# Attention of layers 2 and 3: the values of two query tiles in one run instead of two halves

**Profile.** How to read it: one execution, slowest core, us unless ns; L and a number is a source line. 1 busy time by engine, 2 the same in 40 slices (tenths; PEclk the granted TensorE clock), 3 DMA queues, 4 the chain that set the end, 5 groups by cost and what they waited for, 6 DMA issues and landing times. The chain is left out here.

```text
span 4681.9 us, 94470 instructions
## 1 busy us (share of the span) xinstructions
PE 4154.4 (89%) x31130; PEld 2711.8 (58%) x31130; DVE 2718.5 (58%) x9169; ACT 2642.3 (56%) x5899; POOL 284.5 (6%) x328
## 2 busy tenths in 40 slices
PE   6989899988964799997999999999659999999997
PEld 4555555555733566674565565655445565655655
DVE  5656566654445311115767767676677766677666
ACT  2767677772340233334757656576337756567664
POOL 1111111110040000000000000000120000000000
PEclk7999999998986799998999999999879999999998
DMA  2000000001000000000000000000000000000000
GB/s 70 2 2 2 2 2 2 2 2 46 1 0 0 1 0 0 0 0 23 6 7 6 7 7 6 6 6 6 1 6 6 6 7 8 7 6 6 6 7 19
DMA packets 22140, 35.10 MB, mean 7 GB/s; under 512 B 4313, under 2 KB 18530, under 8 KB 21218
## 3 DMA queue, kind: packets, MB, share of 16 engines
q1 hardware_dynamic: 21730, 29.94, 2.0%
HBM read 27.84 MB, written 2.10 MB: 6 GB/s over the span
## 5 line engine op out<-in xcount | busy, mean ns | idle before, releaser
L583 ACT COPY pT_L<-ps_t 128x512 f32<-128x512 f32 (+1 forms) x1280 | 646.1, 548 | 757.3 <-PE ps_t L379 757.1
L575 ACT ACTIVATE sc_L<-sc_L,low_L 128x128 f32<-128x128 f32 (+7 forms) x1024 | 798.9, 783 | 4.6 <-DVE low_L L482 4.6
L379 PE MATMUL ps_t<-ident,sc_L 128*128 128x128 f32 x4608 | 662.3, 280 | 32.2 <-DVE sc_L L492 22.1
L379 PEld LDWEIGHTS ps_t<-ident,sc_L 128*128 128x128 f32 x4608 | 510.3, 141 | 247.8 <-issue 193.2
L368 PE MATMUL ps_s<-kT_L,qT_L 64*128 64x512 f32 (+3 forms) x3072 | 640.6, 522 | 2.3 <-issue 1.7
L395 PE MATMUL ps_o<-pT_L,vv_L 128*64 128x256 f32 (+1 forms) x5120 | 609.2, 368 | 27.1 <-DVE oT_L L496 25.8
L395 PEld LDWEIGHTS ps_o<-pT_L,vv_L 128*64 128x64 f32 x5120 | 329.8, 136 | 354.8 <-issue 134.9
L492 DVE TENSOR_SCALAR sc_L<-sc_L,rinv_L 128x128 f32<-128x128 f32 (+7 forms) x1024 | 486.0, 517 | 18.3
L476 DVE TENSOR_SCALAR_CACHE_REDUCE sc_L<-ps_s 128x512 f32<-128x512 f32 x512 | 333.2, 688 | 177.3 <-PE ps_s L368 177.1
L1171 PEld LDWEIGHTS ps_o<-f_w,hid_F 128*128 128x128 f32 x3328 | 393.2, 192 | 64.6 <-issue 59.3
L368 PEld LDWEIGHTS ps_s<-kT_L,qT_L 64*128 64x128 f32 x3072 | 255.5, 187 | 286.1 <-issue 223.7
(11 more groups left out here) (330 smaller groups left out, 5280.4 us busy)
## 6 DMA issues: line engine op xcount, KB each, us to landing
wbuf_L<-in_wqkv SPq DMA_DIRECT2D x64, 192.0 KB, 2.3
f_w<-in_f_w SPq DMA_DIRECT2D x2, 2304.0 KB, 10.8
f_w<-in_f_w SPq DMA_DIRECT2D x2, 1024.0 KB, 7.0
out_x<-x SPq DMA_DIRECT2D x4, 512.0 KB, 3.2
wmod<-in_wmod SPq DMA_DIRECT2D x1, 1536.0 KB, 6.6
w_out<-in_w_out SPq DMA_DIRECT2D x2, 512.0 KB, 4.3
cos<-in_cos SPq DMA_DIRECT2D x1, 512.0 KB, 5.2
sin<-in_sin SPq DMA_DIRECT2D x1, 512.0 KB, 6.2
```

The source lines that it names most:

```text
L379: mm = nc.tensor.transpose(TURNED[c % 2][:, (q * H + h) * P:(q * H + h + 1) * P], t.sc[:, i % SLOTS, h, (k + q) * P:(k + q + 1) * P], t.id ...
L575: nc.scalar.activation(t.sc[:, i % SLOTS, h, 0:w], t.sc[:, i % SLOTS, h, 0:w], ACT.Exp, bias=t.low[:, r:r + 1], scale=-1.0, accum_out=t.rs ...
L583: nc.scalar.copy(t.pT[:, i // 2 % 2, k * H:(k + m) * H, (i % 2) * P:(i % 2 + 1) * P], TURNED[c % 2][:, 0:m * H * P].rearrange("p (j c) -> ...
```

**Old kernel.**

- time, median of 3 (lowest, highest): 4688.21 us (4686.8, 4688.65)
- profiled execution: its time, its span: 4683.7 us, 4681.9 us
- mean granted TensorE clock: 0.95 of full speed
- PE (TensorE matmul) busy: 4154.4 us, 89%
- DVE (VectorE) busy: 2718.5 us, 58%
- ACT (ScalarE) busy: 2642.3 us, 56%
- first and last matmul of the values (L395): 2166.1 and 4621.4 us

**Reference program.**

```python
score = jnp.einsum('bihd,bjhd->bijh', q, k) / D ** 0.5
masked_score = score * mask + 1e+30 * (mask - 1.0)     # causal
wmat = jax.nn.softmax(masked_score, axis=2)
out = jnp.einsum('bijh,bjhd->bihd', wmat, v).reshape(b, l, H * D)
return out @ W_out
```

**Patch.**

`values` loses its argument `part`: all its waits come first, then all key tiles, then the signal. It is called in odd steps only, with the same j as before.

```diff
-                def values(n, j, part, side):
+                def values(n, j, side):
                     K = 2 * j + 2
-                    if part == 0:
-                        pe.wait_ge(t.copied, n * NTC + (turns_of[2 * j + 1][-1] + 1 + CP0))
...
-                        pe.wait_ge(t.o_done, n * PAIRS + (j + O0))
-                    for k in range(K // 2 * part, K // 2 * (part + 1)):
+                    pe.wait_ge(t.copied, n * NTC + (turns_of[2 * j + 1][-1] + 1 + CP0))
...
+                    pe.wait_ge(t.o_done, n * PAIRS + (j + O0))
+                    for k in range(K):
...
-                    if part == 1:
-                        mm.then_inc(t.pv_done, 1)
+                    mm.then_inc(t.pv_done, 1)
...
-                        if s >= 2:
-                            values(n, (s - 2) // 2, s % 2, side)
-                        elif not first:
-                            values(n - 1, PAIRS - 1, s % 2, 1 - side)
+                        if s % 2 and s >= 3:
+                            values(n, (s - 3) // 2, side)
+                        elif s == 1 and not first:
+                            values(n - 1, PAIRS - 1, 1 - side)
...
-                    for part in range(2):
-                        values(n, PAIRS - 1, part, 1)
+                    values(n, PAIRS - 1, 1)
```

More of the change, by code:

```diff
@@ L381, in turn @@
                     mm.then_inc(t.tr_done, 1)
-                def values(n, j, part, side):
+                def values(n, j, side):
                     K = 2 * j + 2
-                    if part == 0:
-                        pe.wait_ge(t.copied, n * NTC + (turns_of[2 * j + 1][-1] + 1 + CP0))
[L387 to L390, removed]
-                        pe.wait_ge(t.o_done, n * PAIRS + (j + O0))
-                    for k in range(K // 2 * part, K // 2 * (part + 1)):
+                    pe.wait_ge(t.copied, n * NTC + (turns_of[2 * j + 1][-1] + 1 + CP0))
+                    if j == 0:
+                        await_unit_read(pe, n, 2)
+                    elif j == 2:
+                        await_unit_read(pe, n, 5)
+                    pe.wait_ge(t.o_done, n * PAIRS + (j + O0))
+                    for k in range(K):
                         q0 = 0 if k < K - 1 else P
```

**Estimate beforehand.** The prediction took TensorE to set the pace in layers 2 and 3. Savings of 37.6 and 25.8 us, sum 63.4 us, less 18 us for new waits gave 45 us off: 4643 us, with 8 in 10 between 4612 and 4690.

**Outcome.** Faster: a run takes 1.1% less time than it did.

| | before | after |
|---|---|---|
| time, median | 4688.21 us (5 runs, 4686.45 to 4691.42) | 4633.81 us (5 runs, 4632.28 to 4640.04) |
| ratio, 95% interval | | 0.9887 (0.9876 to 0.9899) |
| profiled execution: span | 4681.9 us | 4631.6 us |
| mean granted clock | 0.95 | 0.951 |
| PE busy | 4154.4 us, 89% | 4135.4 us, 89% |

The change takes 54.4 us off (1.1%); I had forecast 45 us off. From the first output projection of a batch to the next, every batch of layers 2 and 3 is 5.7 to 7.3 us shorter.

What follows compares the result with a forecast made beforehand.

Steps and rivals of the forecast that it cites:

- TensorE is the bound, and its stretches run back to back: Layers 2 and 3, where the change acts: TensorE sets the pace, 609.2 us busy with only 27.1 us idle before it.
- Merging saves one remainder of 0.147 us for each half that goes, 37.6 us: Values runs, 4 first halves in each of 64 groups: 0.147 us per stretch beyond its instructions, 256 x 0.147 = 37.6 us saved.
- The condition, that scores to turns costs no more than scores to values: Where a first half goes: merging saves a remainder of 0.147 us if scores to turns costs what scores to values did.
- The wait for the output copy goes, 25.8 us: Before the first half of values: its wait for VectorE's output copy, 25.8 us, goes, the copy being a step old in odd steps.
- New waits, 18 us: After row 3's scores, turns follow at once without values as cover: 18 us taken off over 256 places for new waits.
- The one wait I had named, the second chunk of row 4's scores behind VectorE: Row 4's second chunk needs row 3 taken out by VectorE, two pieces of 0.69 us, where 1.95 us of values covered it.
- The way to a slower kernel, a piece of 0.69 us exposed at two places: At two of each group's four removed places: 88 us lost against 63 us gained, 4713 us; slower by over 0.2%: chance 0.13.

**Why the prediction was right, and which of its steps missed.**

Main cause: TensorE sets the pace in these layers, and each run of values (the matmuls of softmax weights times v) costs it about 0.15 us beyond its matmuls. The change makes 248 runs fewer: in a steady group of layer 2, whose period fell from 33.67 to 32.96 us, the merging saves 0.61 us, and about 38 us of the 54.4 us in all. With both halves kept, but moved into one step, one ahead of its scores and one behind them, the kernel took 4675.7 us against 4633.8 us with one run there. The second part is the wait for VectorE's copy of the previous output. With that copy moved ahead of the row scaling in the kernel before, and nothing else, the kernel took 4660.3 us against 4685.9 us. The same reordering made to the changed kernel gave 4636.6 us, no gain, so the change contains it. The two parts, 38 and 26 us, add up to more than 54.4 us, because the change also moved other waits, at a net cost.

- **TensorE is the bound, and its stretches run back to back.** Right, but for short waits. What each TensorE stretch of a group gained or lost adds up to the whole change of its period, 33.67 to 32.96 us.
- **Merging saves one remainder of 0.147 us for each half that goes, 37.6 us.** Right in size: 0.15 or 0.16 us at all four places. The count was off by little: in each of the eight last groups of a batch the two halves of the last pair already stood together, so 248 go and not 256, and the term comes to 37.8 us. The remainder does not depend on what follows: 16 instructions of a first half took 1.88 us to turns, and 1.88 us to scores where the halves stood around the scores. The condition, that scores to turns costs no more than scores to values, held (1.05 against 1.12 us for row 3, the wait taken off, and within 0.01 us at the other three places). The Trainium skill, page "TensorEngine Tiling (Array Packing)", section Key Properties, says that a change of tiling mode drains TensorE. The scores are 64x128, the values 128x64 and the turns 128x128 in the rows, so a half that goes takes one change with it, and the remainder could be such a drain. The trace is in line with that, but no run here splits the values without a change of shape, so the drain as the cause is not shown. With the first half between turns (the transposes of the weights), where a run adds two changes, eight turns took 0.09 us more to the values than to a unit (the next group's projection), so the price is not the same for each.
- **The wait for the output copy goes, 25.8 us.** Right in the main: the idle time before the values went from 27.1 to 5.0 us. What is left is 0.62 us at each of the eight ends of a batch, where no odd step with turns and scores lies between.
- **New waits, 18 us.** This is the step that missed, in its parts though not in its sum. No row gave the 18 us. The one wait I had named, the second chunk of row 4's scores behind VectorE, came at 0.19 us a group, 12 us. I had not seen that two other waits would change place. The unit of step 5 now waits for VectorE to read the one ahead of it (0.44 us a group, 28 us), and the unit of step 6 no longer waits for ScalarE to read kT (0.57 us a group, 36 us). With the smaller differences in steps 5 to 7 and behind row 3 (0.31 more, 0.17 less) all waits but the output copy's come to 0.94 us more and 0.74 us less a group: 0.20 us, 13 us net, against the 18 us taken off. That the two are close is luck: larger waits than the one I had named cancelled.
- **The way to a slower kernel, a piece of 0.69 us exposed at two places.** It did not happen in this kernel. But the same whole runs put at the end of the even step took 4834.9 us, 149 us more than before: they waited 122.0 us for the output copy, and units waited 53.6 us for ScalarE to read kT. With the output copied out a step earlier they took 4695.6 us, still 62 us over the change. There, in step 6, the way from turns to unit was 1.38 us longer in each group, because ScalarE had to get past its two longest exponentials before it read kT; other waits were 0.84 us shorter. My argument looked at what each removed half had covered, not at what the enlarged run covers. The gain depends on that: the runs in steps 5 and 7 give ScalarE and VectorE the time that they need there.

What stays open: about 6 us between the two traces at the ends of batches, how the remainder of a run divides between entering and leaving it, and what in TensorE takes it.

**What to carry to other kernels.**

Where TensorE is the bound, read the cost of a stretch from start to start over several lengths: the part that does not grow with the length is what merging saves, here 0.15 us a run. Then ask of the place, as well as of the merging: a long run of matmuls is cover for the other engines. The same runs one step earlier cost 200 us more than one step later, and still 62 us more when VectorE's output copy moved with them. Two ways of removing one wait, here moving VectorE's copy ahead and starting TensorE's run later, don't add up.

**What the runs showed of the hardware that I had not expected.**

A run of column-tiled matmuls (array shape 128x64, the values) costs the same remainder whether a row-tiled stretch (64x128, the scores) or a full one (128x128, transposes or a unit) follows: 8 instructions of 256 columns took 1.01 or 1.02 us to transposes, to scores and to a unit, 16 took 1.88 us to transposes and to scores. Entering such a run from full-array transposes cost 0.09 us more than going on to another full-array stretch (1.02 against 0.93 us for eight transposes).
